# A graph-attention layer on one core: no seed in the sums, and another order inside each step

## The chip, the cores and the metric

The kernel runs on one core of a Trainium2 chip. The metric is the device time of one execution in microseconds; lower is better. TensorE, VectorE, ScalarE, GpSimd and SyncE stand in the profile as PE, DVE, ACT, POOL and SP; SP issues all transfers.

## The reference

For each of 8 batches, x has 1024 rows of 128 features, and adj is 1024 by 1024 of int32. The inputs are drawn from a fixed seed: adj is 1 with probability 0.00195312 and else 0, so there are two ones in a row on average; of the 8192 rows in this draw, 1128 have none.

```
h = max(layernorm(x), 0)
e_k = leaky_relu((h * a_k) @ h.T, 0.2)          for k = 0..3
alpha = where(adj == k + 1, e_k, -9e15)         for k = 0..3
out = x + softmax(alpha, axis=-1) @ h
```

A row in which adj has no code from 1 to 4 has all its scores at -9e15, so its softmax is uniform and its result is x plus the mean of h. This is what the seed of the kernel before provides for.

## The kernel before, in words

**Tiles.** A batch has T = 8 tiles of P = 128 rows; tile n of the whole run is tile n % 8 of batch n // 8 (G = 64 in all). The scores of one batch are symmetric, so only the upper triangle is computed: 9 pieces of 512 columns (PIECES), each in three passes of fp32r products (`score`, L544 to L560), put alternately into two banks of PSUM. ScalarE makes the negative part (`below_zero`, L730), VectorE adds it and keeps the row maximum (`leaky_scores`, L855), which frees the bank. After the last piece of a batch comes its maximum (`batch_max`), which TensorE transposes (`spread_max`, L542) and VectorE reduces to the batch's shift in three small operations (`batch_shift`, L868 to L873). ScalarE then takes exponentials, chunk by chunk (`exponential`, L735).

**Products.** The int32 adj tile is packed to int8 codes by GpSimd or ScalarE (`pack`, L405 and L741), transposed by a DMA (`turn_codes`, L341), and multiplied onto the exponentials. The columns at and right of the diagonal come from the stored exponentials (`right_part(n)`, L891, both inputs in SBUF, 1024 columns for tile 0 down to 128 for tile 7). Those left of it are blocks of earlier tiles that TensorE transposes into PSUM (`turn_left(n)`, L573, none for tile 0 up to 7 for tile 7), and then VectorE multiplies (`left_part(n)`, L896). Both write into one of three buffers of pm. `aggregate(n)` (L602) multiplies pm of tile n, in 8 blocks (`add_block`, L594), by the rows of h with a column of ones, and adds it to 8 accumulators in three banks of PSUM (BANKS: blocks 0 to 2, 3 to 5, 6 and 7). At a batch's end ScalarE copies them out (`evict`, L752), VectorE takes the reciprocal of the sums (`invert`, L907), and GpSimd scales and adds x (`scale`, L451; `add_x`, L457).

**The seed.** Ahead of a batch's first aggregate, `add_seed` (L577) writes a very small multiple of the sum of all rows of h into the three banks: six products, two a bank, by a matrix of 2^-106. They wait for the banks to be evicted and start the accumulation (`start`), so that every block adds to them. GpSimd makes the sum of the rows in five operations: `halve_rows` (L428) at place 1, `sum_rows` and `round_sum` (L432 to L443) at place 7.

**Looks.** `look(b, u)` (L902) tests a quarter of a batch's codes for others than 0 and 1 by a bitwise AND and OR on VectorE, four a batch. At the end `decide` reduces these tests and a test of the shifts, and `decide_sums` (L937) a test of all reciprocals of sums. `SEED` is 2^-106 and `LEAST_SUM` 2^-71. A sum is in doubt if its reciprocal is over 1 / LEAST_SUM but not over 0.5 / (SEED * 1024), which is 2^95: a row without ones has the sum SEED * 1024 = 2^-96 from the seed alone. One lane in doubt sets the flag (L951), which all engines load (L387, L514, L658, L797, L1017).

**The general path.** Where the flag is not 0, every engine runs a loop over the 8 batches that computes all of the reference anew, for any codes 0 to 4, and stores it over the first result. x and adj are loaded again (L389 to L397). VectorE, GpSimd and ScalarE normalise. Then comes each of the 8 tiles of a batch, unrolled in the loop: TensorE transposes its rows (L674), ScalarE makes four scaled and rounded copies of them (L819) and VectorE the four rests (L1047). VectorE fills a mask tile (L1053) and for each of the four codes compares adj with the code (L1055), TensorE makes the scores of 128x1024 in six products of 512 columns (L683), and VectorE copies them where the code is met (L1061, `copy_predicated`, from PSUM). TensorE waits for the picks before (L678):

```python
for a in range(4):
    eng.wait_ge(g_picked, (b * T + t) * 4 + a + 1)
    stand_alone(eng)
```

`g_picked` starts at 1, so the scores of a code wait until the code before is picked. VectorE then takes the row's minimum (the values are negated scores), the bias and the leaky form (L1064 to L1071), ScalarE the exponential with its row sum (L824), TensorE 8 transpositions (L691), ScalarE two copies of them (L829), TensorE 8 products by the rows of h (L696), and VectorE the reciprocal, the scaling and the addition of x, for which its queue waits (L1072 to L1080). TensorE's and ScalarE's work on the next tile's rows begins when these 8 products are done (L816). In the profiled execution before, the flag is 0 and none of this runs.

**The order.** Every engine's queue is written out by hand over steps s = 8 to 73; c = s // 8 is the batch whose scores are made in the step, and r = s % 8 is called the step's place here. From batch 1 of the products on, in step s tile s - 9 gets its right and left product and tile s - 10 is aggregated; so at place 1 it is tile 0 of the batch before c (no left blocks) that is multiplied, and at place 0 its predecessor's tile 7. Queues in a step before:
- TensorE (L635 to L654): scores (two pieces at place 0, one elsewhere), left blocks (`turn_left` waits for the exponentials and for the left product of the tile before), `spread_max` at place 0, seed at place 2, blocks of the tile before, transposes of h at places 4 and 5.
- VectorE (L982 to L1013): right product, looks (place 3: one, 4: two, 7: one), leaky scores, at place 0 `batch_shift` and the second leaky scores, rounding of h at 5 and 6, left product, `batch_max` at 7, statistics at 1, 3 and 5, `invert` at 2.
- GpSimd (L485 to L512): waits for the step's right product, then for its looks, packs the codes of two steps ahead (places 4, 5 and 7 are ScalarE's from batch 2 of the codes on), then scales at 3 and 5, adds at 5 and 6, makes normalising factors at 0 and 2, the sum of rows at 1 and 7.
- `score` waits until the bank it takes was freed by `leaky_scores` of two pieces before (L548 to L550).

Of the kernel before, what the change touches and what calls it, by code (L numbers as in the profile page):

```python
# [29 lines left out]
SEED = 2.0 ** -106  # L30
# [3 lines left out]
def build(nc, x, adj, a0, a1, a2, a3, out):  # L34
# [27 lines left out]
    LOOKS = {3: (0,), 4: (1, 2), 7: (3,)}  # L62
# [43 lines left out]
    with ctx:  # L106
# [10 lines left out]
        tiny = sb("tiny", [P, P], F32R)  # L117
# [36 lines left out]
        hs4 = sb("hs4", [P, 4, D + 1])  # L154
        hs1 = sb("hs1", [P, W])
        hs_hi = sb("hs_hi", [P, W], F32R)
        hs_lo = sb("hs_lo", [P, W], F32R)
        agg_sb = sb("agg_sb", [P, T, W])
        inv = sb("inv", [P, B, T])
        in_doubt = sb("in_doubt", [P, B, T])  # L160
# [65 lines left out]
        halved = sem("halved")  # L226
        summed = sem("summed")
        rounded = sem("rounded")
        seeded = sem("seeded")
# [82 lines left out]
        with nc.Block() as block:  # L312
# [88 lines left out]
            def _(eng):  # L401
# [20 lines left out]
                def halve_rows(c):  # L422

                    rows = h_sb[:, c % HS]
                    eng.wait_ge(h_ready, (c + 1) * T)
                    if c:
                        eng.wait_ge(summed, c)
                    eng.tensor_tensor(hs4[:, :, :], rows[:, 0:4, 0:D + 1], rows[:, 4:8, 0:D + 1], ALU.add).then_inc(halved, 1)  # L428

                def sum_rows(c):  # L430
                    eng.wait_ge(halved, 2 * c + 1)
                    eng.tensor_tensor(hs4[:, 0:2], hs4[:, 0:2], hs4[:, 2:4], ALU.add).then_inc(halved, 1)  # L432
                    eng.wait_ge(halved, 2 * c + 2)
                    eng.tensor_tensor(hs1[:, 0:D + 1], hs4[:, 0], hs4[:, 1], ALU.add).then_inc(summed, 1)

                def round_sum(c):

                    eng.wait_ge(summed, c + 1)
                    if c:
                        eng.wait_ge(seeded, c)  # L440
                    eng.tensor_copy(hs_hi[:, :], hs1[:, :]).then_inc(rounded, 1)
                    eng.wait_ge(rounded, 2 * c + 1)
                    eng.tensor_tensor(hs_lo[:, :], hs1[:, :], hs_hi[:, :].bitcast(F32), ALU.subtract).then_inc(rounded, 1)  # L443

# [21 lines left out]
                eng.memset(tiny[:, :].bitcast(F32), SEED).then_inc(zeroed, 1)  # L466
                eng.memset(hs1[:, D + 1:W], 0.0).then_inc(zeroed, 1)
# [11 lines left out]
                halve_rows(0)  # L479
                sum_rows(0)  # L480
                round_sum(0)
# [3 lines left out]
                for s in range(T, LAST):  # L485
# [22 lines left out]
                    if r == 1 and c < B:  # L508
                        halve_rows(c)
                    if r == 7 and c < B:  # L510
                        sum_rows(c)
                        round_sum(c)  # L512
# [8 lines left out]
            def _(eng):  # L521
# [55 lines left out]
                def add_seed(b):  # L577

                    eng.wait_ge(rounded, 2 * b + 2)
                    for k, tiles in enumerate(BANKS):  # L580
# [5 lines left out]
                        n = len(tiles)  # L586
                        for part, sums in enumerate((hs_lo, hs_hi)):
                            ins = eng.matmul(acc[:, k, 0:n * W], tiny[:, :], sums[:, :].unsqueeze(1).to_broadcast([P, n, W]),  # L588
                                             start=(part == 0), stop=False, skip_group_check=True)
                    ins.then_inc(seeded, 1)  # L590
# [44 lines left out]
                for s in range(T, LAST):  # L635
# [5 lines left out]
                    if n is not None and n % T:  # L641
                        turn_left(n)
# [460 lines left out]
```

## Time and profile before

| | us |
|---|---|
| median of 3 runs | 254.43 (254.06 to 255.65) |
| the profiled execution | 253.75 |
| its span, first to last instruction | 251.6 |
| TensorE busy | 224.5 |
| VectorE busy | 207.0 |
| ScalarE busy | 164.2 |
| GpSimd busy | 141.3 |

A busy engine need not be the one that sets the time: the rows are to be read by what ended each idle stretch, and an operation that waits inside for a port has that wait in its duration. Weight loads of TensorE (PEld) lie beside its products. In a timeline, rows of one line that follow each other are merged, with their count.

### The profile page before, as it was taken

Reading aid. Unit: us, or ns where it says so; the run is one execution under the profiler, and the core shown is the slowest. Engines: PE = TensorE matmul, PEld = TensorE weight load, DVE = VectorE, ACT = ScalarE, POOL = GpSimd, SP = SyncE. Lnnn points to the kernel's source line nnn. Section 1 sums busy time; section 2 is a strip of 40 time slices with the busy share of each in tenths; the row PEclk is TensorE's granted clock in tenths of the full one; section 3 lists DMA queues with packets and bytes.
Section 4 is the critical chain, followed back from the end, with each engine's and each line's share of the span. In section 5 each row is a group of like instructions: output and inputs, shape, how many; then the busy total and the mean of one; then the engine's idle time right before and its main releaser. Section 6 shows DMA issues by size and latency. Waiting matters only on the chain.

```text
span 251.6 us, 5169 instructions
## 1 busy us (share of the span) xinstructions
PE 224.5 (89%) x1714; PEld 208.5 (83%) x1714; DVE 207.0 (82%) x517; ACT 164.2 (65%) x266; POOL 141.3 (56%) x188
## 2 busy tenths in 40 slices
PE   7775489899879999899989999899999999999960
PEld 7663279898769999799979898889999999999950
DVE  3657797976998899988998899889978989779681
ACT  2888974777785886697686768687687755181000
POOL 3899499126767649466756666666556373402400
PEclk9999569999999999999999999999999999999996
DMA  6999999999989969976999789986996563200212
GB/s 185 402 336 259 244 365 265 302 239 254 217 109 297 151 179 261 225 239 194 241 268 270 196 134 267 249 163 209 218 235 212 204 146 64 85 3 0 84 34 59
DMA packets 60813, 50.71 MB, mean 202 GB/s; under 512 B 36208, under 2 KB 52592, under 8 KB 60784
## 3 DMA queue, kind: packets, MB, share of 16 engines
q1 hardware_dynamic: 60784, 50.35, 81.7%
q8 instruction: 15, 0.25, 0.5%
q14 instruction: 14, 0.11, 0.2%
HBM read 37.75 MB, written 4.19 MB: 167 GB/s over the span
## 4 chain that ended last, share of the span: by engine, by line
PE 65%; DVE 18%; ACT 7%; issue 6%; POOL 1%; DMA 1%; ACTq 0%
PE acc L594 37%; PE scores L557 14%; PE left L573 9%; DVE e_sb L855 4%; DVE pm L891 4%; PE acc L588 3%; DVE odd L902 3%; DVE pm L896 2%; ACT below L730 2%; DVE stats L835 2%; PE turn L531 2%; DMA x_sb<-in_x 1%; ACT h_sb L708 1%; DVE mv L840 1%; ACT hT_hi L714 1%
## 5 line engine op out<-in xcount | busy, mean ns | idle before, releaser
L594 PE MATMUL acc<-h_sb,pm 128*128 128x129 f32 x1024 | 125.2, 276 | 1.6 <-DVE pm L896 1.3
L594 PEld LDWEIGHTS acc<-h_sb,pm 128*128 128x128 f32 x1024 | 119.5, 192 | 4.1 <-issue 4.0
L730 ACT ACTIVATE below<-scores 128x512 f32<-128x512 f32 x68 | 40.5, 597 | 46.0 <-PE scores L557 44.3
L405 POOL TENSOR_SCALAR w<-adj_sb 128x1024 int8<-128x1024 uint32 x44 | 47.4, 1083 | 36.4 <-DVE pm L891 33.0
L855 DVE CUSTOM_DVE_ANT_0 e_sb<-scores,below 128x512 f32<-128x512 f32 x68 | 46.6, 686 | 21.6 <-ACT below L730 21.4
L891 DVE TENSOR_TENSOR pm<-w_t,e_sb 128x1024 f32<-128x1024 int8 (+3 forms) x64 | 59.8, 936 | 1.9 <-ACT e_sb L735 1.7
L735 ACT ACTIVATE e_sb<-e_sb,neg_shift 128x1024 f32<-128x1024 f32 (+1 forms) x40 | 42.0, 1057 | 9.9 <-DVE neg_shift L873 9.9
L557 PE MATMUL scores<-hT_lo,haT_hi 128*128 128x512 f32 (+3 forms) x90 | 36.3, 404 | 6.3 <-ACT haT_lo L722 5.5
L896 DVE TENSOR_TENSOR pm<-w_t,left 128x128 f32<-128x128 int8 (+6 forms) x56 | 38.1, 681 | 2.7 <-PE left L573 2.5
L573 PE MATMUL left<-ident,e_sb 128*128 128x128 f32 x224 | 34.3, 275 | 5.8 <-DVE pm L896 5.7
L573 PEld LDWEIGHTS left<-ident,e_sb 128*128 128x128 f32 x224 | 26.2, 141 | 12.4 <-issue 10.1
L451 POOL TENSOR_TENSOR o_sb<-agg_sb,inv 128x512 f32<-128x512 f32 x14 | 16.7, 1194 | 31.3 <-DVE pm L891 22.7
L557 PE MATMUL scores<-hT_hi,haT_hi 128*128 128x512 f32 (+3 forms) x90 | 32.0, 356 | 0.0
L557 PE MATMUL scores<-hT_hi,haT_lo 128*128 128x512 f32 (+3 forms) x90 | 31.8, 353 | 0.0
L708 ACT ACTIVATE h_sb<-x_sb,shift,rstd 128x128 f32<-128x128 f32 x64 | 27.5, 484 | 5.2 <-POOL shift L420 5.2
L902 DVE SCALAR_TENSOR_TENSOR odd<-w_t,odd 128x512 int32<-128x512 int32 x32 | 26.0, 812 | 0.3
L557 PEld LDWEIGHTS scores<-hT_lo,haT_hi 128*128 128x128 f32 x90 | 17.5, 194 | 7.9 <-ACT haT_lo L722 4.3
L741 ACT CAST w<-adj_sb 128x1024 int8<-128x1024 uint32 x20 | 20.7, 1035 | 0.0
L557 PEld LDWEIGHTS scores<-hT_hi,haT_hi 128*128 128x128 f32 x90 | 17.4, 193 | 2.1
L457 POOL TENSOR_TENSOR o_sb<-o_sb,x_sb 128x512 f32<-128x512 f32 x14 | 18.1, 1297 | 0.5 <-DVE pm L891 0.5
L557 PEld LDWEIGHTS scores<-hT_hi,haT_lo 128*128 128x128 f32 x90 | 17.6, 196 | 0.5
L835 DVE BATCH_NORM_STATS2 stats<-x_sb 128x6 f32<-128x128 f32 x64 | 14.2, 279 | 3.7 <-DMA x_sb<-in_x 3.7
(84 smaller groups left out, 226.6 us busy)
## 6 DMA issues: line engine op xcount, KB each, us to landing
adj_sb<-in_adj SPq DMA_DIRECT2D x32, 1024.0 KB, 6.2
x_sb<-in_x SPq DMA_DIRECT2D x7, 512.0 KB, 5.5
out<-o_sb SPq DMA_DIRECT2D x7, 512.0 KB, 3.8
w_t<-w SPq DMA_TRANSPOSE x64, 5.6
x_sb<-in_x SPq DMA_DIRECT2D x2, 256.0 KB, 3.1
out<-o_sb SPq DMA_DIRECT2D x2, 192.0 KB, 2.1
out<-o_sb SPq DMA_DIRECT2D x1, 128.0 KB, 1.8
a_col<-in_L_gnn_a SPq DMA_DIRECT2D x4, 0.5 KB, 5.8
```

The costliest lines, as they stand in the source:

```text
L405: eng.tensor_scalar(codes_of, adj_of, 1.0, 0.0, ALU.mult, ALU.add).then_inc(packed, 1)
L557: ins = eng.matmul(bank[:, at:at + hi - lo], lhs[:, c % 2, rows], rhs[:, c % 2, cols], start=(n == 0), stop=(n == 2))
L573: ins = eng.transpose(left[:, i * P:(i + 1) * P], e_tile(b * T + i)[:, (t - i) * P:(t - i + 1) * P], ident[:, :])
L594: return eng.matmul(acc_block(i), pm[:, n % PS, i * P:(i + 1) * P], h_sb[:, n // T % HS, n % T, 0:D + 1], start=False, stop=(n % T == T - ...
L708: nc.scalar.activation(h_sb[:, c % HS, t, 0:D], x_sb[:, c % XS, t], ACT.Relu, bias=shift[:, c % 2, t:t + 1], scale=rstd[:, c % 2, t:t + 1] ...
L730: nc.scalar.activation(below[:, i % RS], score_bank(i), ACT.Relu, scale=SLOPE - 1.0).then_inc(below_ready, 1)
L735: nc.scalar.activation(e_sb[:, b % 3, lo:hi], e_sb[:, b % 3, lo:hi], ACT.Exp, bias=neg_shift[:, b:b + 1]).then_inc(e_ready, 1)
L741: nc.scalar.copy(codes_of, adj_of).then_inc(packed_by_act, 1)
L855: eng.tensor_tensor_reduce(e_piece(i), score_bank(i), below[:, i % RS], 1.0, -3.0e38, ALU.add, ALU.max, row_max[:, b % 2, k:k + 1]).then_i ...
L891: eng.tensor_tensor(pm[:, n % PS, t * P:N], codes(n)[:, t * P:N], e_tile(n), ALU.mult).then_inc(right_done, 1)
L896: eng.tensor_tensor(pm[:, n % PS, 0:t * P], codes(n)[:, 0:t * P], left[:, 0:t * P], ALU.mult).then_inc(left_done, 1)
L902: eng.scalar_tensor_tensor(odd[:, :], w_t[:, b % 2, u].bitcast(I32), OTHER_BITS, odd[:, :], op0=ALU.bitwise_and, op1=ALU.bitwise_or).then_ ...
```

## The change

The seed goes, with GpSimd's five operations and TensorE's six products a batch. Now the first block of each bank of a batch starts the accumulation (`await_bank`, and the `start` flag), and waits for the eviction of that bank alone. As a row without ones now has the sum 0, each sum is raised to at least 2^-72 by one more small operation of VectorE ahead of each reciprocal, and `decide_sums` compares the largest reciprocal with one bound, 2^71 (two operations in place of three). The general path itself is not changed.

The order within a step changes. On TensorE the left blocks come ahead of the scores. On VectorE `batch_shift` and then the left product follow the right product, ahead of look and leaky scores. The looks stand one each at places 2, 3, 4 and 6; GpSimd's queue waits for a look at these places, by the same line as before.

```diff
-    LOOKS = {3: (0,), 4: (1, 2), 7: (3,)}
+    LOOKS = {2: (0,), 3: (1,), 4: (2,), 6: (3,)}
...
@@ GpSimd
-                halve_rows(0)
-                sum_rows(0)
-                round_sum(0)
                 pack(T)
...
-                    if r == 1 and c < B:
-                        halve_rows(c)
-                    if r == 7 and c < B:
-                        sum_rows(c)
-                        round_sum(c)
...
@@ TensorE
-                def add_seed(b):
...
+                def await_bank(n, i):
+
+                    if n % T == 0 and i % PER_BANK == 0:
+                        b = n // T
                         if b:
-                            eng.wait_ge(evicted, 3 * (b - 1) + k + 1)
-                        else:
-                            eng.wait_ge(lo_ready, 4)
+                            eng.wait_ge(evicted, len(BANKS) * (b - 1) + i // PER_BANK + 1)
+                        elif i == 0:
+
+                            eng.wait_ge(split, 4)
                             eng.wait_ge(leaky_ready, PIECES)
...
                 def add_block(n, i):
 
+                    await_bank(n, i)
                     return eng.matmul(acc_block(i), pm[:, n % PS, i * P:(i + 1) * P], h_sb[:, n // T % HS, n % T, 0:D + 1],
-                                      start=False, stop=(n % T == T - 1), skip_group_check=True)
+                                      start=(n % T == 0 and i % PER_BANK == 0), stop=(n % T == T - 1), skip_group_check=True)
...
+                    n = at_step(s, LEFT_LAG)
+                    if n is not None and n % T:
+                        turn_left(n)
                     if s < G:
                         for i in pieces(s):
                             score(i)
-                    n = at_step(s, LEFT_LAG)
-                    if n is not None and n % T:
-                        turn_left(n)
...
-                        if n % T == 0:
-                            add_seed(n // T)
...
@@ VectorE
-                    eng.reciprocal(inv[:, b], agg_sb[:, :, D]).then_inc(inv_ready, 1)
+
+                    eng.tensor_scalar(sums[:, :], agg_sb[:, :, D], LEAST_SUM / 2, None, ALU.max).then_inc(sums_ready, 1)
+                    eng.wait_ge(sums_ready, b + 1)
+                    eng.reciprocal(inv[:, b], sums[:, :]).then_inc(inv_ready, 1)
...
                 def decide_sums():
                     eng.wait_ge(inv_ready, B + 2)
-                    eng.tensor_scalar(in_doubt[:, :, :], inv[:, :, :], 0.5 / (SEED * N), None, ALU.is_gt).then_inc(doubts, 1)
+                    eng.tensor_reduce(most[:, :], inv[:, :, :].rearrange("p b t -> p (b t)"), AX_X, ALU.max).then_inc(doubts, 1)
                     eng.wait_ge(doubts, 1)
-                    eng.scalar_tensor_tensor(in_doubt[:, :, :], inv[:, :, :], 1.0 / LEAST_SUM, in_doubt[:, :, :],
-                                             op0=ALU.is_gt, op1=ALU.subtract).then_inc(doubts, 1)
-                    eng.wait_ge(doubts, 2)
-                    eng.tensor_reduce(lanes[:, 2:3], in_doubt[:, :, :].rearrange("p b t -> p (b t)"), AX_X,
-                                      ALU.max).then_inc(lanes_ready, 1)
+                    eng.tensor_scalar(lanes[:, 2:3], most[:, :], 1.0 / LEAST_SUM, None, ALU.is_gt).then_inc(lanes_ready, 1)
...
+                    if r == 0 and 2 <= c <= B:
+                        batch_shift(c - 1)
+                    n = at_step(s, LEFT_LAG)
+                    if n is not None and n % T:
+                        left_part(n)
                     if r in LOOKS and c <= B:
                         for u in LOOKS[r]:
                             look(c - 1, u)
                     if s < G:
                         leaky_scores(pieces(s)[0])
-                    if r == 0 and 2 <= c <= B:
-                        batch_shift(c - 1)
                     if s < G and r == 0:
                         leaky_scores(pieces(s)[1])
                     if r in (5, 6) and c + 1 < B:
                         split_hT(c + 1, r - 5, turn[:, :])
-                    n = at_step(s, LEFT_LAG)
-                    if n is not None and n % T:
-                        left_part(n)
```

## Rows read from the trace of the kernel before

**Rows 1.** The page, parts 1 and 2: busy time of TensorE, its granted clock
```profile
PE 224.5 (89%) x1714; PEld 208.5 (83%) x1714; DVE 207.0 (82%) x517; ACT 164.2 (65%) x266; POOL 141.3 (56%) x188
...
PEclk9999569999999999999999999999999999999996
```

**Rows 2.** By stretch: length, busy time and instructions of engines, PEclk, DMA share, GB/s
```profile
20.90:28.80 7.90, 1.70 (x10) 0.98 (x9) 4.86 (x17) 7.48 (x15) 5.07 (x7) 0.81 1.20 212
...
32.00:36.00 4.00, 3.40 (x11) 3.03 (x12) 3.56 (x10) 4.00 (x8) 3.67 (x7) 0.50 1.10 353
...
119.98:147.52 27.54, 26.38 (x208) 24.65 (x208) 24.98 (x62) 20.90 (x35) 17.58 (x23) 1.00 1.07 229
```

**Rows 3.** Timeline of TensorE: start, length, engine, line, operation, tile, count, idle before
```profile
130.52 0.63 PE L573 MATMUL left<-ident,e_sb 128*128 128x128 f32 x4 [1.12 <-DVE pm L896]
...
141.87 1.95 PE L594 MATMUL acc<-h_sb,pm 128*128 128x129 f32 x16
143.58 0.47 PE L557 MATMUL scores<-hT_lo,haT_hi 128*128 128x512 f32 x1
143.89 0.39 PE L557 MATMUL scores<-hT_hi,haT_lo 128*128 128x512 f32 x1
144.12 0.40 PE L557 MATMUL scores<-hT_hi,haT_hi 128*128 128x512 f32 x1
...
147.27 0.43 PE L588 MATMUL acc<-hs_lo,tiny 128*128 128x390 f32 x1
...
148.33 1.95 PE L594 MATMUL acc<-h_sb,pm 128*128 128x129 f32 x16
```

**Rows 4.** Timeline of the end, from 244 us
```profile
246.11 0.27 PE L656 MATMUL turn<-ident,lane 128*1 128x128 f32 x1 [1.81 <-DVE lane L947]
...
246.42 0.28 DVE L949 TENSOR_REDUCE all_lanes<-turn 1x1 f32<-1x128 f32 x1 [0.36 <-PE turn L656]
246.73 0.14 DVE L951 TENSOR_SCALAR flag<-all_lanes 1x1 int32<-1x1 f32 x1
```

**Rows 5.** Groups (busy us, mean ns), an issue, a wait (ns min/median/max)
```profile
L735 ACT ACTIVATE e_sb<-e_sb,neg_shift 128x1024 f32<-128x1024 f32 (+1 forms) x40 | 42.0, 1057 | 9.9 <-DVE neg_shift L873 9.9
...
L891 DVE TENSOR_TENSOR pm<-w_t,e_sb 128x1024 f32<-128x1024 int8 x8 | 9.8, 1220 | 0.9 <-ACT e_sb L735 0.8
...
L730 ACT ACTIVATE below<-scores 128x512 f32<-128x512 f32 x68 | 40.5, 597 | 46.0 <-PE scores L557 44.3 <-DVE row_max L855 0.5
...
L708 ACT ACTIVATE h_sb<-x_sb,shift,rstd 128x128 f32<-128x128 f32 x64 | 27.5, 484 | 5.2 <-POOL shift L420 5.2
...
L931 DVE TENSOR_REDUCE lanes<-odd 128x1 f32<-128x512 int32 x1 | 0.7, 687 | 0.0
...
L921 DVE SCALAR_TENSOR_TENSOR o_sb<-acc,inv,x_sb 128x128 f32<-128x128 f32 x8 | 2.3, 345 | 0.1
...
L929 DVE TENSOR_SCALAR odd<-odd 128x512 int32<-128x512 int32 x1 | 0.4, 421 | 0.0
...
x_sb<-in_x SPq DMA_DIRECT2D x7, 512.0 KB, 5.5
...
L1092 DVEq EVENT_SEMAPHORE  x1: 21/21/21, 0.7 to 0.7; - x1
```

**Rows 6.** Timeline of TensorE in batch 1
```profile
29.46 0.63 PE L557 MATMUL scores<-hT_hi,haT_lo 128*128 128x512 f32 x1
...
29.89 0.63 PE L557 MATMUL scores<-hT_hi,haT_hi 128*128 128x512 f32 x1
```

**Rows 7.** Timeline of VectorE
```profile
127.05 2.25 DVE L902 SCALAR_TENSOR_TENSOR odd<-w_t,odd 128x512 int32<-128x512 int32 x2
...
142.07 0.29 DVE L868 TENSOR_REDUCE top<-left 128x1 f32<-128x128 f32 x1
...
142.72 0.68 DVE L855 CUSTOM_DVE_ANT_0 e_sb<-scores,below 128x512 f32<-128x512 f32 x1
...
143.32 1.08 DVE L896 TENSOR_TENSOR pm<-w_t,left 128x896 f32<-128x896 int8 x1
```

More of the change, by code:

```diff
@@ L28 @@
 LEAST_PER_A = SLOPE * 128.0
-SEED = 2.0 ** -106
 LEAST_SUM = 2.0 ** -71
@@ L116, in build @@
         ident = sb("ident", [P, P])
-        tiny = sb("tiny", [P, P], F32R)
         neg_half = sb("neg_half", [P, T])
@@ L153, in build @@
         pm = sb("pm", [P, PS, N])
[L154 to L157, printed above, removed]
         agg_sb = sb("agg_sb", [P, T, W])
         inv = sb("inv", [P, B, T])
-        in_doubt = sb("in_doubt", [P, B, T])
+        sums = sb("sums", [P, T])
+        most = sb("most", [P, 1])
         o_sb = sb("o_sb", [P, T, D])
@@ L225, in build @@
         evicted = sem("evicted")
[L226 to L229, printed above, removed]
+        sums_ready = sem("sums_ready")
         inv_ready = sem("inv_ready")
@@ L420, in norm_factors @@
                     eng.tensor_tensor(shift[:, at, cols], neg_mean[:, cols], rstd[:, at, cols], ALU.mult).then_inc(shift_sem, 1)
[L422 to L443, printed above, removed]
                 def scale(b, half):
@@ L465, in _ @@
                 eng.memset(h_sb[:, :, :, D:D + 1], 1.0).then_inc(zeroed, 1)
-                eng.memset(tiny[:, :].bitcast(F32), SEED).then_inc(zeroed, 1)
-                eng.memset(hs1[:, D + 1:W], 0.0).then_inc(zeroed, 1)
                 for half in range(2):
@@ L575, in turn_left @@
                     ins.then_inc(left_ready, 1)
-                def add_seed(b):
-                    eng.wait_ge(rounded, 2 * b + 2)
-                    for k, tiles in enumerate(BANKS):
+                def await_bank(n, i):
+                    if n % T == 0 and i % PER_BANK == 0:
+                        b = n // T
                         if b:
-                            eng.wait_ge(evicted, 3 * (b - 1) + k + 1)
-                        else:
-                            eng.wait_ge(lo_ready, 4)
+                            eng.wait_ge(evicted, len(BANKS) * (b - 1) + i // PER_BANK + 1)
+                        elif i == 0:
+                            eng.wait_ge(split, 4)
                             eng.wait_ge(leaky_ready, PIECES)
[L586 to L590, printed above, removed]
                 def add_block(n, i):
+                    await_bank(n, i)
                     return eng.matmul(acc_block(i), pm[:, n % PS, i * P:(i + 1) * P], h_sb[:, n // T % HS, n % T, 0:D + 1],
-                                      start=False, stop=(n % T == T - 1), skip_group_check=True)
+                                      start=(n % T == 0 and i % PER_BANK == 0), stop=(n % T == T - 1), skip_group_check=True)
                 def await_products(n):
@@ L626, in _ @@
                     eng.matmul(acc[:, 0, 0:P], ident[:, :], ident[:, :], start=True, stop=True)
-                eng.wait_ge(zeroed, 6)
+                eng.wait_ge(zeroed, 4)
                 for i in range(PIECES):
@@ L917, in finish_last @@
                             eng.wait_ge(agg_done, G - 1)
-                        eng.reciprocal(inv[:, b, lo:lo + n], acc_rows(k, n)[:, :, D]).then_inc(inv_ready, 1)
+                        eng.tensor_scalar(sums[:, lo:lo + n], acc_rows(k, n)[:, :, D], LEAST_SUM / 2, None,
+                                          ALU.max).then_inc(sums_ready, 1)
+                        eng.wait_ge(sums_ready, b + k + 1)
+                        eng.reciprocal(inv[:, b, lo:lo + n], sums[:, lo:lo + n]).then_inc(inv_ready, 1)
                         eng.wait_ge(inv_ready, b + k + 1)
```

## The prediction

> **What bounds the kernel now.** The page first: TensorE is busy for 89% of the span and nearly always at its upper clock, lower in slices 5 to 7 [rows 1]. The table by stretch next: the steady batches repeat every 27.54 us, with 26.4 us of TensorE and 25.0 of VectorE in each [rows 2]. TensorE's timeline shows the rest: the seed takes 1.06 us (147.27 to 148.33); at place 5 it stands 1.12 us ahead of the left blocks at 130.52, released by VectorE's left product, which comes last in its step [rows 3]; other waits are small. So a period is some 25.3 us of work, 1.06 of seed and 1.1 of waiting for VectorE. Last, the end of VectorE's timeline: sums and looks become one flag at 246.87, which every engine reads, and nothing is behind it but the leaving of the program, 4.7 us to the end of the span [rows 4]. The general path costs nothing today because the flag is 0.
>
> **The change has two parts of very different size.** One moves some microseconds in the fast path, the other decides whether the fast path is all that runs. I take the second first.
>
> **Does the flag stay 0?** A row of adj without a 1 has all its products 0, so its sum of exponentials is exactly 0. Before, the seed made this sum 2^-106 times 1024, that is 2^-96, and `decide_sums` takes a reciprocal above 2^95 out of doubt again. After, the sum is raised to 2^-72, its reciprocal is 2^72, and the test asks for more than 2^71: such a row sets the flag. The ones are drawn with probability 0.00195312, so a row of 1024 has none with probability .135; the draw of the reference has 1128 such rows of 8192. One would do. Nor can the flag be left aside: without the seed the fast path gives such a row x alone, where the reference has x plus the mean of h. So all eight batches are computed twice, the second time by the path after the flag.
>
> **What the general path costs.** Its engines hand one tile to each other in a chain; there are 64 tiles in a loop of 8 batches. The trace doesn't show it, so I price each link by the nearest row.
> - (a) The tile's own rows: a transposition .27, four scalings of 128x128 on ScalarE (.48 each), four on VectorE (.345 each), hops of .04 (246.11 and .27 to 246.42) [rows 4, 5]: .27 + 1.9 + 1.4 + .2 = 3.8.
> - (b) Four times scores and picking. The scores of code a+1 wait until code a is picked, though there are two banks. Six products of 512 columns: pitch .43 at 1.2 GHz (29.46 to 29.89), .23 at 2.4 GHz (143.89 to 144.12) [rows 3, 6]: 2.8 or 1.55 with the last one's tail. The predicated copy of 128x1024 has no row; nearest is the product of 1024 elements, 1.22 [rows 5]; bounds .85 (as a one-input row: .42 for 512) and 2.4 (each element twice). With hops and waits .3: 4.3 or 3.1, four times 17.2 or 12.3. The compare of 1024 (.42 for 512) and the fill of the mask lie beside the products.
> - (c) Minimum 1.3 (.69 for 512), bias .3, leaky 1.2, exponential 1.15, eight transpositions with two copies of 512 (.60 each) 1.8 to 2.2, then eight blocks, which now take 1.71 (141.87 to 143.58) and at the lower clock twice that, hops .5 [rows 3, 5]: 10.1 or 8.1.
> - Waits and register operations: a wait takes .02 [rows 5]; about thirty on the chain, .6 to 1.
> A tile is 32 us with TensorE at 1.2 GHz, 25 at 2.4 GHz.
> - Head of a batch: x lands after 5.5, eight normalisations 3.9 [rows 5], and an estimated 8 for statistics, factors, transpositions and roundings, each a few small operations: some 17 us, and 136 for eight.
>
> Which level? After the stretch from 20.9 to 28.8, in which TensorE was busy for 1.70 of 7.90 us, the pitch of the scores is .43 at 29.5 [rows 6], and the granted clock is still .50 from 32 to 36, with TensorE busy for 3.4 of 4 us [rows 2]. In (c) and (a) TensorE has nothing to do for over 5 us in a row, in (b) it works some 60% of the time. So I take the lower level for most of a tile, 30 us: 64 x 30 = 1920. The Trainium skill, "TensorE: Matmul & The Clock Gate", section "What's actually happening", says that 1.2 GHz is the default and that only activity releases 2.4 GHz; the trace agrees (.50 from 32 to 36). By that rule each tile begins at the lower level and may rise while its scores run, which would give some 27 us, 190 less in all; by my own taking, 30.
>
> **The fast path.** It still is there, in front.
> - TensorE: the seed's 1.06 a batch goes; the first one, 1.9 at the lower clock, is partly replaced by blocks at that clock: .9. Left blocks first, with the left product made right behind the right product: the wait of 1.1 can go. The eviction is now awaited by the blocks, a bank at a time, behind .9 of scores: hidden.
> - New: at place 0 the maximum is read and worked (142.07 to 142.72), then left product 7 takes 1.00 and the leaky scores .69 until the bank of the next scores is free; with the .31 until it is read this is 2.65, and TensorE has 1.8 to do: .8 of stall a batch [rows 3, 7].
> - VectorE: looks and right products meet GpSimd. Two looks took 2.25 behind a scaling on GpSimd [rows 7], where I put two alone at 1.4; with the right products such waits come to 2.4 a period now, the rest of 25.0 being VectorE's own work. A look at place 6 now holds back GpSimd's pack and addition until they meet right product 6. I put VectorE's period at 22.6 own + .15 for the added operation + 1.5 waiting for the maximum + 2.2 to 2.8 at the port = 26.7, above TensorE's 25.8.
> - GpSimd loses its five operations, off the path. The end: three operations of .2 more, one less.
> Three steady batches at .84, the ends 5: 7.5 less. 253.75 - 7.5 = 246.2; the loops' way in is in place of the leaving.
>
> **The sum,** against the profiled execution of 253.75 us, which lies .68 under the median of 254.43, nothing at this size: 246 + 136 + 1920 = 2302. Predicted: 2300.
>
> **The rivals.**
> - *The flag stays 0.* Then only the fast path counts: 246 to 247, faster by 3%. It is decided by one number, whether a row without ones reaches the test. For it: the change moves looks and order, all of which pays in the fast path alone. Against: 1128 rows, and a result that would be wrong in each. Chance .06, of which .05 for faster and .01 for the new stall and the port eating the seed's gain up.
> - *TensorE stays at 2.4 GHz, and the links are as short as their rows:* 25 a tile, 1600 + 120 + 246: 1970. For it: four bursts of products a tile with gaps of 1.5 only. Chance .22.
> - *The picking is dear:* a predicated copy at its upper bound, 2.4, adds 4.7 a tile, and every hop with a register in its wait .1 more: 30 + 4.7 + 3 = 37.7 a tile, 2413 + 150 + 246: 2810. For it: neither has a row in this trace. Chance .24.
> - *The tiles overlap.* If VectorE's picking of one tile ran beside the softmax of another, a tile would be VectorE's own work: 1.4 + 1.0 + 4 x (.7 + 1.2) + 2.8 + .5 = 13.3, so 1240. Against: VectorE's queue waits for the tile's sums before it goes on. Chance .04.
>
> **How the numbers follow.** The forecast, 2100 to 2600, has .44 and 2300 is its value. The range for 8 in 10 takes in most of the two neighbours: 1850 to 2950. Both signs can be told from no change at 1%. Slower .94, the general path in any form; faster .05; same .01.
>
> **What would show it.** After flag_ready rows of the lines of the general path, 32 predicated copies a batch, and TensorE's granted clock near its lower level behind the fast path. A tile from one fill of the mask to the next of 30 us; four scores at 2.8 each; a copy of 1.2. If there are no such rows, the reading of the flag is wrong. In front of them the fast path without rows of the seed, its flag some 7 us earlier than 246.9. A tile under 24 would make the chain wrong, over 38 the prices.

## The result and the profile after

The changed kernel takes 2382.67 us (median of 4 runs, 2377.83 to 2398.51) beside 255.04 us for the kernel before (254.06 to 256.2). The ratio is 9.35, with a 95% interval of 9.288 to 9.415. The flag is set, and all eight batches are computed a second time. The profiled execution took 2380.62 us. Here and below, medians and ranges hold all runs of a kernel, while ratios and their intervals leave out single executions that fell into a slower state.

The page of the changed kernel, parts 1, 2 and 5 (busy us and share of each engine; the granted clock in 40 slices; groups with busy us, mean ns, idle time before and its releaser):

```profile
span 2378.8 us, 16710 instructions
...
PE 1275.4 (54%) x4866; PEld 964.3 (41%) x4866; DVE 1058.5 (44%) x1822; ACT 426.0 (18%) x858; POOL 140.6 (6%) x210
...
PEclk9999666556665566556555565655566655566665
...
L637 PE MATMUL scores<-hT_hi,haT_lo 128*128 128x512 f32 x256 | 171.5, 670 | 298.1 <-DVE haT_lo L1003 190.0
...
L1017 DVE COPY_PREDICATED below<-w,scores 128x1024 f32<-128x1024 int32 x128 | 165.1, 1290 | 268.5 <-PE scores L637 268.5
...
L773 ACT ACTIVATE haT_hi<-turn,neg_a 128x128 fp32r<-128x128 f32 x256 | 73.0, 367 | 250.1 <-PE turn L628 250.1
```

Read against [rows 1], the first four slices look as before, with an upper clock. In the other 36 no engine is busy for more than 60%, and the clock lies between its two levels. The first group holds 256 products of one kind, two halves of two codes in 64 tiles; TensorE waits 298.1 us ahead of them, 190 of it for the tile's own rows. The predicated copy, which stands on no line of the trace before, waits 268.5 us for the scores of even codes. Each waits for the other: this is a chain handed round, not a saturated engine.

The timeline of the changed kernel where the fast path ends and the general one begins (start, length, engine, line, operation, tile, count, idle before):

```profile
241.32 0.14 DVE L907 TENSOR_SCALAR flag<-all_lanes 1x1 int32<-1x1 f32 x1
243.04 0.40 SPq L384 DMA_DIRECT2D x_sb<-in_x  x1
...
246.90 0.87 DVE L987 BATCH_NORM_STATS2 stats<-x_sb 128x6 f32<-128x128 f32 x4 [5.43 <-DMA x_sb<-in_x]
...
250.54 1.65 ACT L760 ACTIVATE h_sb<-x_sb,shift,rstd 128x128 f32<-128x128 f32 x4 [27.49 <-POOL shift L412]
...
261.44 0.91 DVE L1009 MEMSET below<- 128x1024 f32 x1 [0.16 <-issue]
```

The flag is written at 241.46, 5.4 us before that of [rows 4]. From it to the first fill of a tile are 20.0 us: 5.4 until x is there, 3.6 for statistics and factors, 3.5 for the normalisations, 7.4 for transpositions, roundings and the first tile's rows. The fills go on to 2345.22. Inside a batch two of them are 30.93 us apart in the mean of 56 (28.4 to 32.5); from the last tile of a batch to the first of the next it is 50.2 in the mean of 7, which leaves 19.3 for a head. The whole: 241.5 + 20.0 + 7 x 19.3 + 64 x 30.93 = 2376, and 4.5 up to the 2380.62.

The chain of waits of the changed kernel from the blocks of its first tile to those of its second (start, length, engine, tile or line; x counts records):

```profile
283.17 3.75 PE acc L650 x16
...
290.09 2.91 PE scores L637 x6
293.24 1.30 DVE below L1017
294.55 0.14 issue
294.68 2.91 PE left L637 x6
...
303.85 1.64 PE left L637 x6
305.73 1.30 DVE below L1017
307.17 1.23 DVE agg_sb L1020
308.54 0.16 DVE agg_sb L1023
308.70 1.15 DVE pm L1025
310.03 0.98 issue
311.01 0.20 ACT pm L778
311.34 1.96 PE acc L645 x8
313.40 0.59 ACT pm L783
314.13 3.75 PE acc L650 x16
317.88 0.23 PE turn L628
318.24 1.15 ACT haT_hi L773 x4
```

Six products of scores take 2.91 at the lower level and 1.64 at the upper. From scores to the next scores it is 4.59 us (290.09 to 294.68), of which 2.91 and 1.30 are work and .38 is hand-over: .24 until VectorE starts and .14 back. In this tile three codes fall on the lower level and one on the upper.

### The profile page after: what moved, and what is told of

Read it like the earlier page. It is cut to its first block, busy times and chain, and to the rows that moved or that the text cites. A ratio compares the mean times of both kernels' runs of the same rounds, so it can differ in the third digit from the quotient of the medians.

```text
span 2378.8 us, 16710 instructions
## 1 busy us (share of the span) xinstructions
PE 1275.4 (54%) x4866; PEld 964.3 (41%) x4866; DVE 1058.5 (44%) x1822; ACT 426.0 (18%) x858; POOL 140.6 (6%) x210
## 4 chain that ended last, share of the span: by engine, by line
PE 50%; DVE 27%; issue 12%; ACT 7%; DMA 2%; POOL 1%; DVEq 1%; SPq 0%; ACTq 0%; POOLq 0%
PE scores L637 15%; DVE below L1017 14%; PE left L637 13%; PE acc L650 10%; PE acc L645 5%; DVE agg_sb L1020 3%; ACT haT_hi L773 3%; DVE pm L1025 3%; PE acc L550 3%; DVE haT_lo L1003 2%; DMA x_sb<-in_x 2%; ACT pm L783 2%; PE scores L516 1%; PE left L532 1%; POOL rstd L410 1%
## 5 line engine op out<-in xcount | busy, mean ns | idle before, releaser
L637 PE MATMUL scores<-hT_hi,haT_lo 128*128 128x512 f32 x256 | 171.5, 670 | 298.1 <-DVE haT_lo L1003 190.0
L1017 DVE COPY_PREDICATED below<-w,scores 128x1024 f32<-128x1024 int32 x128 | 165.1, 1290 | 268.5 <-PE scores L637 268.5
L1017 DVE COPY_PREDICATED below<-w,left 128x1024 f32<-128x1024 int32 x128 | 165.1, 1290 | 249.4 <-PE left L637 249.4
L650 PE MATMUL acc<-h_sb,pm 128*128 128x128 f32 x1024 | 240.0, 429 | 54.2 <-ACT pm L783 54.2
L637 PE MATMUL left<-hT_hi,haT_lo 128*128 128x512 f32 x256 | 151.4, 591 | 218.9 <-DVE below L1017 218.9
L650 PEld LDWEIGHTS acc<-h_sb,pm 128*128 128x128 f32 x1024 | 223.2, 330 | 78.0 <-issue 78.0
L637 PE MATMUL scores<-hT_hi,haT_hi 128*128 128x512 f32 x256 | 155.7, 608 | 0.0
L637 PE MATMUL scores<-hT_lo,haT_hi 128*128 128x512 f32 x256 | 155.7, 608 | 0.0
L637 PE MATMUL left<-hT_hi,haT_hi 128*128 128x512 f32 x256 | 136.9, 535 | 0.0
L637 PE MATMUL left<-hT_lo,haT_hi 128*128 128x512 f32 x256 | 136.8, 535 | 0.0
L550 PEld LDWEIGHTS acc<-h_sb,pm 128*128 128x128 f32 x1024 | 123.2, 193 | 6.1 <-issue 3.1
```

The costliest lines, as they stand in the source:

```text
L550: return eng.matmul(acc_block(i), pm[:, n % PS, i * P:(i + 1) * P], h_sb[:, n // T % HS, n % T, 0:D + 1], start=(n % T == 0 and i % PER_BA ...
L637: ins = eng.matmul(g_scores[a % 2][:, cols], lhs[:, 0, a * P:(a + 1) * P], rhs[:, 0, cols], start=(n == 0), stop=(n == 2))
L650: ins = eng.matmul(acc[:, 2, 0:D], g_probT[:, k * P:(k + 1) * P], h_sb[:, 0, k, 0:D], start=(k == 0), stop=(k == T - 1))
L1017: eng.copy_predicated(g_masked, g_hit, g_scores[a % 2]).then_inc(g_picked, 1)
```

## The experiments

The runs fall into three questions. Does the flag alone decide, and for the reason given? What did the change do to the fast path? What sets the 31 us of a tile?

### Flag: the changed kernel with a test that rows without ones pass

```
-  eng.tensor_scalar(lanes[:, 2:3], most[:, :], 1.0 / LEAST_SUM, None, ALU.is_gt)
+  eng.tensor_scalar(lanes[:, 2:3], most[:, :], 4.0 / LEAST_SUM, None, ALU.is_gt)
```

> The changed kernel with one number other: the test of the reciprocals asks for more than 2^73 in place of 2^71, so a row without ones is left at x alone and the general path doesn't run. Theory A (all of the slowdown is the path after the flag): about 5.5 us under the kernel before, 249 us, as the flag of the changed kernel is written at 241.46 us in its trace and that of before at 246.87. Rival B (something in the changed fast path is slow, or the engines' code is costly in itself): over 1000 us. Prediction's own term for the fast path: 7.5 us less, 247.

Measured: 250.65 us (248.88 to 251.71), before 254.5 (median of 19), ratio .9875 [.9783, .9967]. Nothing but a constant differs, and 2130 us are gone. The reciprocals lie above 2^71 and not above 2^73, as 2^72 does. So the flag decides, and the largest reciprocal is the one that the prediction worked out. The fast path of the change gained 1.3% by the ratio (.3 to 2.2 by its interval), not 3%, and takes 1.6 us more than the 249 expected here. Its flag:

```profile
244.25 0.14 DVE L907 TENSOR_SCALAR flag<-all_lanes 1x1 int32<-1x1 f32 x1
```

That is 2.9 us later than in the trace of the changed kernel, with the same instructions up to there but for the constant. Nearly all of it arises before 61 us: the maximum of the second batch is reduced at 60.90 here and at 58.04 there, with a granted clock of .89 and .91 up to then. So from a single trace the gain of the fast path is known to some 3 us only.

### Flag: the kernel before, with rows without ones left in doubt

```
   eng.scalar_tensor_tensor(in_doubt[:, :, :], inv[:, :, :], 1.0 / LEAST_SUM, in_doubt[:, :, :],
-                           op0=ALU.is_gt, op1=ALU.subtract)
+                           op0=ALU.is_gt, op1=ALU.max)
```

> The kernel before, seed and old order, in which one operation of the decision is other (the larger of the two tests in place of their difference), so that rows without ones set the flag; all else as before, result complete. Theory A (the slowdown is the general path and nothing of the new order or the missing seed): flag at 246.9 and then the 2137 us of the changed kernel, 2386 in all. Rival B (the general path is slow because of what the change left behind, as its code's place or missing buffers): not within 1% of that.

Measured: 2397.49 us in one run. The timeline of this kernel around its flag:

```profile
247.71 0.14 DVE L951 TENSOR_SCALAR flag<-all_lanes 1x1 int32<-1x1 f32 x1
249.15 0.40 SPq L392 DMA_DIRECT2D x_sb<-in_x  x1
...
267.66 0.91 DVE L1053 MEMSET below<- 128x1024 f32 x1 [0.16 <-issue]
```

The seed, the old order and the old looks are all there, and the general path behind them takes as long as in the changed kernel to within .5%: 19.8 to the first fill (from 247.85), tiles of 31.2, and 2397.49 beside the 2386 expected. So the slowdown is the price of the general path, and no part of it that could be told from noise belongs to the new order. Together the two runs settle it from both sides: the changed kernel without the flag is fast, the kernel before with it is slow.

### Fast path: the new order alone, with the seed

```
-    LOOKS = {3: (0,), 4: (1, 2), 7: (3,)}
+    LOOKS = {2: (0,), 3: (1,), 4: (2,), 6: (3,)}
...
-                    if s < G:
-                        for i in pieces(s):
-                            score(i)
                     n = at_step(s, LEFT_LAG)
...
                         turn_left(n)
+                    if s < G:
+                        for i in pieces(s):
+                            score(i)
...
+                    if r == 0 and 2 <= c <= B:
+                        batch_shift(c - 1)
+                    n = at_step(s, LEFT_LAG)
+                    if n is not None and n % T:
+                        left_part(n)
                     if r in LOOKS and c <= B:
```

> The kernel before with the new order alone (left blocks ahead of scores, maximum and left product ahead of looks and leaky scores, looks at places 2, 3, 4, 6), seed kept, result complete. Theory A (the reorder hands the bound to VectorE, whose period is 27.2 us in the changed kernel and some .3 more with the seed's sums on GpSimd): 253 to 255, no change. Rival B (the order is what wins, the seed was hidden): 249 to 250, all of the gain.

Measured: 253.11 us (252.21 to 257.46, 10 runs), ratio .9969 [.9929, 1.0009]: no difference that can be told. The period of a steady batch is 27.47 us, before 27.54. The time came as expected, but the reason given for it does not show: in the chain of waits from 113 to 141 us TensorE's products hold over 80% (the blocks 38.3, the scores 26.9, the left blocks 10.9, the transpositions of h 3.8, the seed 3.7), so VectorE is not alone the bound in this kernel.

### Fast path: no seed alone, in the old order

The constant of the test is the one of the first experiment, so that the fast path is alone; rows without ones get x without the mean of h.

```
-                        if n % T == 0:
-                            add_seed(n // T)
...
-                                      start=False, stop=(n % T == T - 1), skip_group_check=True)
+                                      start=(n % T == 0 and i % PER_BANK == 0), stop=(n % T == T - 1), skip_group_check=True)
```

> The kernel before without the seed, old order and old looks; the test asks for more than 2^73, so rows without ones are left at x alone and the general path doesn't run. Theory A (TensorE sets the time of the old order, the seed lies on its path with its whole length): .9 + 7 x 1.0 and a little from GpSimd, 246 to 248, that is better than with the new order. Rival B: 253 to 255, the seed covered the eviction or a wait for VectorE.

Measured: 248.62 us (248.19 to 252.27), just over the 246 to 248 expected, ratio .9799 [.9704, .9893]; the period is 26.98. The seed's 1.06 us a batch goes from TensorE, but .5 of it comes back. TensorE's timeline of this kernel:

```profile
127.87 0.63 PE L532 MATMUL left<-ident,e_sb 128*128 128x128 f32 x4 [1.53 <-DVE pm L850]
```

The wait for VectorE's left product at place 5 was 1.12 in [rows 3] and is 1.53 here. VectorE is what TensorE runs into once the seed is gone. Without the seed, the old order is no worse than the new one: 26.98 beside 27.21 in the first experiment.

### Fast path: the maximum ahead of the scores, with the seed

VectorE's timelines ahead of the maximum, first in the changed kernel, then in the kernel with the new order alone:

```profile
138.78 0.29 DVE L822 TENSOR_REDUCE top<-left 128x1 f32<-128x128 f32 x1 [1.76 <-PE left L501]
```

```profile
141.55 0.29 DVE L868 TENSOR_REDUCE top<-left 128x1 f32<-128x128 f32 x1 [1.50 <-PE left L542]
```

VectorE now reads the maximum before left product 7, but TensorE still spreads it behind six products of scores. This kernel moves TensorE's side as well:

```
+                    if r == 0 and 2 <= c <= B:
+                        spread_max(c - 1)
                     if s < G:
                         for i in pieces(s):
                             score(i)
-                    if r == 0 and 2 <= c <= B:
-                        spread_max(c - 1)
```

> The kernel before with the new order, seed kept, and one step more: at place 0 TensorE transposes the maximum ahead of the two scores, not behind them. Theory A (in the new order VectorE is the bound and stands 1.76 us for this transposition): 1.2 us less in each of 6 batches than the order alone, 246 to 248. Rival B (TensorE with the seed is the bound at 26.0 a batch anyway): under 1 us less than the order alone.

Measured: 251.4 us (249.71 to 252.95, 10 runs), ratio .9902 [.9866, .9938]; the period is 26.63. The wait is gone, as its timeline shows, but the time is 3 to 5 us above the 246 to 248 that I had expected:

```profile
138.23 0.29 DVE L868 TENSOR_REDUCE top<-left 128x1 f32<-128x128 f32 x1 [0.22 <-PE left L542]
```

The chain of waits of the same kernel, its summary and the seed in it, says why:

```profile
by line: PE acc L594 51.1%; PE scores L557 23.5%; PE left L573 10.6%; PE acc L588 4.1%; PE turn L531 3.4%; DVE hT_lo L845 2.2%; DVE e_sb L855 2.0%; ACT below L730 2.0%; PE left L542 0.8%; issue 0.6%; DVE row_max L855 0.3%
...
144.77 1.04 PE acc L588 x6
```

TensorE holds 93.5% of this stretch of the chain, from 119 to 150 us. The freed 1.3 us of VectorE are worth only .84 a batch, as TensorE with the seed's 1.04 is the next bound.

### Fast path: the same without the seed

The first experiment's kernel with the same move.

> The changed kernel with the general path kept from running (test at 2^73; rows without ones stay at x alone) and the maximum transposed ahead of the scores of place 0. Theory A (VectorE's wait of 1.76 us for the transposition is what kept e1's period at 27.2): a period of 26.0 to 26.4, limited by VectorE's own work and port waits, 245 to 246. Rival B (TensorE sets it, at its 25.0 of work): 25.2 a batch, 240 to 242. Rival C (the wait moves on to another place): period over 27.

Measured: 243.99 us (242.15 to 244.58), 1 us under the 245 to 246 expected, ratio .9594 [.9536, .9653], with a period of 26.24. With the maximum early the seed's removal is worth 7.4 us (251.4 to 243.99), in the order of the change 2.5 (253.11 to 250.65), in the old order 5.9 (254.5 to 248.62):

| order | with seed, us | period | without seed, us | period |
|---|---|---|---|---|
| old | 254.5 | 27.54 | 248.62 | 26.98 |
| of the change | 253.11 | 27.47 | 250.65 | 27.21 |
| maximum early on both engines | 251.4 | 26.63 | 243.99 | 26.24 |

By the ratios and their intervals these three are 7.8 (give or take 1.8), 2.4 (2.6) and 5.1 (2.4) us: the first and the second differ, the one of the old order can be told from neither. Nor is it a matter of the steady batches alone. In the early order their period falls by .39, and of the 5.7 us between the two profiled executions (249.71 and 244.01) some 3 arise in the last three batches.

### Fast path: a version that beats both kernels

Rows without ones need the seed. It is kept, with one rounded product to a bank instead of two: the mean of h that those rows get is rounded once, and everything is computed.

```
-                    eng.tensor_tensor(hs_lo[:, :], hs1[:, :], hs_hi[:, :].bitcast(F32), ALU.subtract).then_inc(rounded, 1)
...
-                        for part, sums in enumerate((hs_lo, hs_hi)):
-                            ins = eng.matmul(acc[:, k, 0:n * W], tiny[:, :], sums[:, :].unsqueeze(1).to_broadcast([P, n, W]),
-                                             start=(part == 0), stop=False, skip_group_check=True)
+                        ins = eng.matmul(acc[:, k, 0:n * W], tiny[:, :], hs_hi[:, :].unsqueeze(1).to_broadcast([P, n, W]),
+                                         start=True, stop=False, skip_group_check=True)
```

> The new order with the seed kept and the maximum transposed ahead of the scores (as e5), and the seed made of one rounded product a bank in place of two; the sum of the rows is then rounded to fp32r, every other value is as before. Theory A (with the maximum early, TensorE is the bound and the seed stands in its chain with 1.04 us a batch): half of the seed's 1.06 in each of 7 batches and .9 of the first, some 4 us under e5, 247 to 248, and .973 of the kernel before. Rival B (VectorE takes over as soon as TensorE gets shorter, its own 22.6 and port waits of 3 to 4 being 26.5): under 1 us.

Measured: 246.59 us (245.0 to 249.17, 6 runs), .4 under the 247 to 248 expected, before 254.3, ratio .9694 [.9647, .9741]. It is 3.1% faster than the kernel before, and takes 4.8 us less than with the whole seed. How much of that is TensorE's three products a batch, and how much GpSimd's subtraction that goes with them, was not tried apart. The period is 26.12, where 26.24 was measured without any seed: in a steady batch the half that is left costs nothing that shows.

### Tile: scores one code ahead

The scores of code a+1 wait until code a is picked, though there are two banks of them. Here the wait is one code later:

```
-                    eng.sem_inc(g_picked, 1)
+                    eng.sem_inc(g_picked, 2)
...
-                                eng.wait_ge(g_picked, (b * T + t) * 4 + a + 2)
+                                eng.wait_ge(g_picked, (b * T + t) * 4 + a + 3)
```

> The changed kernel, in whose general path the scores of code a+1 may run while code a is picked, by the second bank that is there (the counter starts one higher, VectorE's waits on it too); result complete. Theory A (a chain from engine to engine; of four links of 2.9 + 1.3 + .3 at 1.2 GHz three picks and hops come to lie beside products): 4.5 us off a tile at the lower clock, and TensorE, now busy without breaks, more often at the upper one: 64 x 4.5 to 64 x 8 less, 1870 to 2090. Rival B (TensorE's products are the chain alone): under 100 us less.

Measured: 2025.1 us in one run, 358 less; a tile is 25.45 (24.6 to 25.9). Its timeline:

```profile
1007.38 0.63 PE L637 MATMUL left<-hT_hi,haT_lo 128*128 128x512 f32 x1
...
1007.83 1.33 DVE L1017 COPY_PREDICATED below<-w,scores 128x1024 f32<-128x1024 int32 x1 [1.96 <-PE scores L637]
...
1010.39 1.36 DVE L1017 COPY_PREDICATED below<-w,left 128x1024 f32<-128x1024 int32 x1 [0.39 <-PE left L637]
...
1012.76 1.32 DVE L1017 COPY_PREDICATED below<-w,scores 128x1024 f32<-128x1024 int32 x1 [0.17 <-DVE w L1011]
```

The second code's products start at 1007.38, before the copy of the first at 1007.83, and the later copies hardly wait for TensorE. The pitch of the copies is now 2.4 to 2.6, where it was 3.3 to 4.6. The tile is 5.5 us shorter for it, in part because the clock rises with it (.67, in the rows of the next experiment).

### Tile: TensorE kept busy by products that nobody reads

The changed kernel with 12 products of the identity behind each transposition of a tile's rows, and 26 behind its last scores, where TensorE has nothing to do:

```
+                            for _ in range(26):
+                                eng.matmul(turn[:, 0:P], ident[:, :], ident[:, :], start=True, stop=True)
```

> The changed kernel, in whose general path TensorE multiplies the identity by itself, 26 times behind the last scores of a tile and 12 times behind the transposition of the next tile's rows, in stretches in which it waits otherwise; the products go nowhere, the result is complete. Theory A (TensorE's clock is at 1.2 GHz in much of the path because it has so little to do, and its products there last twice as long): granted clock .8 or more in place of .60, a tile nearer 27 us than 31, 2100 to 2200. Rival B (the clock is low for another cause, or the length of a tile is not TensorE's): clock and time as before, or longer by the added products, 2380 to 2500.

Measured: 1995.7 us in one run, 387 less with more work in it, and below the 2100 to 2200 that I had expected. By stretch from 500 to 1500 us (length, busy us of TensorE, weight loads, VectorE, ScalarE and GpSimd, then the granted clock, DMA share, GB/s), the changed kernel, the one with scores ahead, and this one:

```profile
500.00:1500.00 1000.00, 498.14 (x1497) 356.75 (x1495) 396.83 (x607) 122.53 (x278) 12.74 (x32) 0.59 0.06 21
```

```profile
500.00:1500.00 1000.00, 518.21 (x1821) 406.72 (x1821) 483.87 (x723) 148.31 (x336) 12.77 (x32) 0.67 0.06 21
```

```profile
500.00:1500.00 1000.00, 697.04 (x4665) 597.02 (x4664) 492.64 (x739) 146.12 (x338) 12.77 (x32) 0.95 0.06 22
```

Its chain of waits, in a tile where the clock had fallen once more:

```profile
1001.95 2.92 PE scores L639 x6
...
1006.54 1.62 PE left L639 x6
1008.16 5.80 PE turn L643 x52
...
1021.13 1.62 PE scores L639 x6
```

The clock goes from .59 to .95, and a tile takes 24.5 us in most places and 25.01 in the mean (up to 29.2, where scores such as those at 1001.95 run at the lower level again). No link of the tile changed but TensorE's, so about 6 of a tile's 31 us are the lower clock. The Trainium skill, "TensorE: Matmul & The Clock Gate", section "What's actually happening", calls the lower clock the default, which activity lifts; these two traces agree, and work that nobody reads counts as activity there.

## Why the prediction was right or wrong

**Does the flag stay 0?** It does not. The arithmetic of 2^-72, 2^72 and 2^71 held, and both flag experiments confirm it. This one step carried the sign and nearly all of the size.

**The sum.** 2302 was worked out; the profiled execution took 2380.62. The 78.6 us between them lie in the terms as follows:

| term | predicted | measured | in all |
|---|---|---|---|
| tile, 64 times | 30 | 31.0 | +66 |
| head, 8 times | 17 | 18.6 (the first 17.1) | +11 |
| fast path up to the flag | 7.5 less than before | 5.4 less | +2 |
| way out behind the flag or the last tile | 6.9 | 6.1 | -1 |

Tile and head are counted as in the prediction, with the transposition, scaling and rounding of a tile's own rows in the tile: 2.9 us from the blocks of the tile before to the fill, and 28.1 in the mean of 64 from the fill to the end of the tile's blocks. In the last tile of a batch these 28.1 are 28.75, so the head of 19.3 that was found from fill to fill holds .7 of a tile.

**The tile.** Link (b), "per code", was priced at 4.3 and 3.1 and measures 4.59 and 3.31. The predicated copy is 1.29, where 1.22 was taken from the product of [rows 5]; its upper bound of 2.4 did not come true, so the picking is not dear. The hand-over inside it was put at .3 and is .38. Link (c) at the lower level was 10.1 before its waits and measures 10.85 with them (307.03 to 317.88); its eight blocks take 3.75, a little over twice the 1.71 of [rows 3]. Link (a) was 3.8 and measures 3.2 from the end of the blocks to the next scores (286.92 to 290.09), as ScalarE's scaling is .367 and not the .48 of [rows 5]; that row also adds a shift and reads SBUF, not PSUM, and no run here shows which of the two it is. With all codes at the lower level this makes 3.2 + 4 x 4.59 + 10.85 = 32.4, where the prediction had 32; the longest tiles are 32.5. That these two agree so well is partly luck, as (a) was .6 too dear and the four codes of (b) 1.2 too cheap. At the upper level it had 25, and the run with TensorE kept busy gives 24.5 to 25. The step that missed is the taking between the two: "most of a tile at the lower level" was put at 30, and only 62 of the 256 codes run at the upper one, which takes 1.3 off 32.4 and gives 31.1.

**The level.** The mean clock of .59 lies near the lower level, as said. In the first tile the first code took 2.91 and the next three 1.64, and the tile 28.4; in 35 of the 64 only the fourth code is at the upper level, in 18 none, in the other 11 two or three. The estimate of some 27 that was made by the rule of the Trainium skill, "TensorE: Matmul & The Clock Gate", is nearer to that first tile than to the mean of 30.93.

**The head.** The first head is 17.1 (20.0 less the 2.9 of its first tile's rows), as predicted: x was there after 5.4 us (5.5 predicted, though 1.6 of the 5.4 passed before its transfer was issued) and the normalisations took 3.5 (3.9). The other seven are 18.6. The timeline between the first two batches shows why:

```profile
501.43 3.75 PE L650 MATMUL acc<-h_sb,pm 128*128 128x128 f32 x16 [0.85 <-ACT pm L783]
505.34 0.35 DVE L1036 SCALAR_TENSOR_TENSOR o_sb<-acc,agg_sb,x_sb 128x128 f32<-128x128 f32 x1 [6.54 <-PE acc L650]
...
507.06 0.39 SPq L384 DMA_DIRECT2D x_sb<-in_x  x1
...
511.83 0.87 DVE L987 BATCH_NORM_STATS2 stats<-x_sb 128x6 f32<-128x128 f32 x4 [6.14 <-DMA x_sb<-in_x]
```

The last blocks of the batch end at 505.2, the transfer of x is issued 1.9 us later, behind the scaling of the last tile and the issue of its store, and the statistics begin at 511.83. That is 6.6 us, and 7.0 in the mean of the seven, where 5.5 had been put down for the landing alone. It is the term of the head that was mis-sized. From the statistics to the first fill it is 14.5 in each batch, 2.9 of it the tile's; the 11.6 that remain had 3.9 and "an estimated 8".

**The fast path.** "26.7, above TensorE's 25.8" is half a microsecond short: the period is 27.21 in the changed kernel. (TensorE's own terms, 25.3 of work and .8 of stall, make 26.1 and not 25.8; VectorE stays above it.) VectorE's wait for the maximum was in the way, as the move of the maximum shows (27.21 to 26.24), but the chain of waits of one period of the first experiment is divided: half on VectorE, some 40% on TensorE. VectorE's timeline and GpSimd's, in its fast path:

```profile
119.48 1.05 POOL L397 TENSOR_SCALAR w<-adj_sb 128x1024 int8<-128x1024 uint32 x1 [2.68 <-DVE odd L856]
...
119.86 0.69 DVE L862 TENSOR_SCALAR sums<-agg_sb 128x8 f32<-128x8 f32 x1
```

The added operation of eight columns had .15 in the sum and takes .69. It ends at 120.55 and GpSimd's pack at 120.53, so it waited: of the seven in the trace the shortest takes .166 and the median .691. The Trainium skill, "SBUF — State Buffer", section "Who interferes with whom", says that a `tensor_scalar` can take the pair of ports that VectorE shares with GpSimd, and that whoever comes second is blocked for the whole instruction; the trace agrees.

One period of the same kernel by stretch, with columns as in [rows 2]:

```profile
112.00:139.20 27.20, 25.39 (x202) 24.12 (x202) 24.86 (x63) 20.82 (x34) 14.07 (x18) 1.00 0.88 231
```

VectorE is busy for 24.86 us, port included, where 22.6 + .15 + 2.2 to 2.8 had been put down: the added operation was dearer, looks and right products together cheaper. It is idle for 2.34, where the sum had only the 1.5 for the maximum. That wait is 1.76, and .58 in smaller waits had no term. The idle time is the mis-sized term. The three steady batches together are .9 us shorter than before, where 2.5 had been put down; the "ends 5", which had no rows, came out at 4.5 in this trace, which makes the 5.4.

TensorE's timeline shows the new stall and one that was not foreseen:

```profile
129.52 0.63 PE L490 MATMUL turn<-ident,h_sb 128*128 128x128 f32 x4 [0.97 <-DVE hT_lo L799]
...
141.26 0.47 PE L516 MATMUL scores<-hT_lo,haT_hi 128*128 128x512 f32 x1 [0.73 <-DVE row_max L809]
```

The stall of the scores at the bank is .73, where .8 was predicted. The wait of 1.1 at place 5 is gone from the left blocks, as predicted, but .97 of it returns there in another place: the second transposition of h waits for VectorE's rounding of the first. "The wait of 1.1 can go" is therefore a step that failed.

**The rivals.** "The flag stays 0" had 246 to 247; the path alone measures 250.65, faster by 1.3% and not by 3. "TensorE stays at 2.4 GHz", 1970, needs what the added products do, and then measures 1995.7. "The picking is dear" falls with the copy of 1.29, though its other half came true: a hop with a register in its wait is .1 to .2 longer than the .04 and .05 of the straight code. "The tiles overlap" has nothing for it in the chain, where each tile's rows come behind the last block of the one before (317.88).

## What to carry to other kernels

Before a kernel's common case is tuned, work out with which numbers the test for its rare case is fed, for the plainest input: a row of zeros, an empty row. Where one engine hands a value to another, move both sides: the reader alone was left waiting 1.5 us, the writer as well gave .84 us a batch, and made the removed work worth 7.4 us in place of 2.5 (by medians, each give or take 2 to 3). Price a serial chain link by link, with .1 to .2 us for each hand-over and both levels of the clock.

## What the runs showed of the hardware

- TensorE's clock in a chain of short bursts: with 50% busy time the granted clock is .59 in the mean of 1000 us, and six products take 2.91 or 1.64 us within one tile. Work without use, beside idle time, raised it to .95 and made the kernel 387 us shorter.
- A hand-over in the loop, where waits compare with a register, takes .14 us from VectorE to TensorE (266.12 to 266.26 in the first tile) and .24 from TensorE to VectorE (293.00 to 293.24). In the straight code ahead of the flag of the same kernel these are .05 (240.65 to 240.70) and .04 (240.97 to 241.01).
- A VectorE operation of eight columns took .69 us in each of the six times that it met a GpSimd operation, and .166 the one time that it met none.
- From the flag's write to the first transfer behind the branch are 1.6 us (241.46 to 243.04) in the changed kernel and 1.3 in the kernel before with its flag set (247.85 to 249.15).
